# Inputs laid out contiguously for each load, q/k weights and rotary tables loaded in halves, and a new order of all work, in a two-layer conditioned transformer on eight cores

### What does this kernel compute?

```python
def layer0(x, cond, ...):
    g1, g2, s1, s2, sh1, sh2 = split(silu(cond) @ ada_w.T + ada_b, 6)
    h = ln(x) * (1.0 + s1) + sh1
    q, k, v = split3(h @ qkv_w.T + qkv_b)
    q = q * cos + rotate_half(q) * sin            # k likewise
    o = softmax(q @ k.T * scale) @ v
    x = x + (o @ proj_w.T + proj_b) * g1
    h2 = ln(x) * (1.0 + s2) + sh2
    return x + (gelu(h2 @ fc1_w.T + fc1_b) @ fc2_w.T + fc2_b) * g2

def layer1(x, cond, ...):
    shift1, scale1, shift2, scale2 = split(swiglu(cond @ w_t1 + b_t1) @ w_t2 + b_t2, 4)
    h = rmsnorm(x, g1) * (1.0 + scale1) + shift1
    x = x + mha(h, w_qkv, b_qkv, w_ao, b_ao)      # rotary on even/odd pairs, softmax
    h = rmsnorm(x, g2) * (1.0 + scale2) + shift2
    return x + swiglu(h @ w_fc + b_fc) @ w_fo + b_fo
```

### Which lines change?

Each load gets an input array of its own, laid out as one contiguous block in the shape in which it is written: rows that were broadcast to all partitions while loading are now repeated in memory, and the chunks of `w_split` lie one behind the other. The load of the q and k weights of layer 0 is split in two (k0, q0), that of the rotary tables in two by token halves (trig0, trig1). The order of the loads, the order of all pieces on every engine, and the engine of many pieces are new, and there is one warm-up piece less. The number of bytes and the arithmetic are as before.

```diff
-NWARM = 38
+NWARM = 37
...
-LOADS = ("cond_b", "cond", "x0", "x1", "ada0", "col", "eye", "qk0", "x2", "x3", "trig", "unit", "v0", "row_v", "ada1", "ada2",
-         "grow", "row", "proj0", "t1", "t2")
+LOADS = ("cond_b", "x0", "x1", "ada0", "col", "eye", "k0", "trig0", "x2", "x3", "unit", "q0", "trig1", "v0", "cond", "row_v",
+         "ada1", "ada2", "grow", "row", "proj0", "t1", "t2")
...
 ELSEWHERE = {
-    **dict.fromkeys([("high", 0, 0, 1), ("high", 0, 1, 0), ("high", 0, 1, 1), ("high", 1, 0, 0)], "dve"),
-    **dict.fromkeys([("high", 0, 0, 0)], "pool"),
...
-    **dict.fromkeys([("high_w", 12), ("high_w", 13), ("high_w", 19)], "dve"),
...
+    **dict.fromkeys([("bias", 0, 1, 0)], "dve"),
+    **dict.fromkeys([("high", 1, 0, 0), ("high", 1, 1, 0), ("high", 1, 1, 1)], "dve"),
+    **dict.fromkeys([("high", 0, 0, 1), ("high", 0, 1, 1)], "pool"),
...
+    **dict.fromkeys([("high_w", 11), ("high_w", 16)], "dve"),
+    **dict.fromkeys([("high_w", 1), ("high_w", 2), ("high_w", 4), ("high_w", 5), ("high_w", 6), ("high_w", 8),
+                      ("high_w", 12), ("high_w", 15), ("high_w", 17), ("high_w", 18), ("high_w", 19)], "pool"),
...
-    **dict.fromkeys([("low_w", 11), ("low_w", 17), ("low_w", 18), ("low_w", 19)], "dve"),
+    **dict.fromkeys([("low_w", 1), ("low_w", 8), ("low_w", 16), ("low_w", 17), ("low_w", 19)], "dve"),
...
+    **dict.fromkeys([("sine", 0, 1, 1), ("sine", 1, 0, 0)], "dve"),
...
 ORDER = {
...
-    ("act", "modulate"): (35, 420, 501,),
+    ("act", "modulate"): (42, 52, 418, 493,),
...
-    ("act", "silu"): (19,),
+    ("act", "silu"): (10,),
...
-    ("dve", "mod_0"): (32, 93,),
+    ("dve", "mod_0"): (39, 95,),
...
-    ("dve", "rows"): (24, 30, 38, 41, 333, 335, 402, 412, 417, 667,),
+    ("dve", "rows"): (12, 36, 47, 49, 329, 330, 405, 411, 416, 670,),
...
-    ("dve", "silu"): (20,),
+    ("dve", "silu"): (11,),
...
-    ("dve", "stats"): (21, 22, 33, 34, 323, 325, 397, 401, 403, 404, 486, 487, 658, 664,),
+    ("dve", "stats"): (6, 7, 44, 45, 312, 314, 401, 403, 407, 408, 477, 479, 662, 667,),
...
-    ("pe", "qk"): (36, 54, 56, 76, 423, 426, 508,),
+    ("pe", "qk"): (43, 63, 64, 79, 422, 432, 501,),
...
-        trig = sb("trig", [P, 2, L])
+        trig = sb("trig", [P, 2, 2, TH])
...
+            def fetch(engine, name):
+
+
+                to, at = target(name), loads[name]
+                if len(to.shape) == 3:
+                    at = at.rearrange("p (k n) -> p k n", k=to.shape[1])
+                return engine.dma_start(to, at)
...
-                        "cond_b": lambda: (cond_b, cond_row.partition_broadcast(P)),
...
-                        "trig": lambda: (trig[:, :, :].rearrange("p w t -> p (w t)"), rope),
-                        "qk0": lambda: [w[:, 0:PROJ[0]].rearrange("p (k n) -> p k n", k=KC)[:, :, 0:2 * C]
-                                        for w in (wf, w_f32)],
...
-                    sp.dma_start(dst, src).then_inc(loaded[name], 16)
+                    fetch(sp, name).then_inc(loaded[name], 16)
...
-                    sp.dma_start(stage[c % NSTAGE][:, :], w_split[:, c * CHUNK:(c + 1) * CHUNK]
+                    sp.dma_start(stage[c % NSTAGE][:, :], w_split[c]
                                  ).then_inc(staged[c % NSTAGE], 16)
...
                 def qk(u, op, h):
                     rooms("qk", u, op, h)
-                    pe.wait_ge(loaded["qkv1" if u else "qk0"], 16)
+                    pe.wait_ge(loaded["qkv1" if u else ("q0", "k0")[op]], 16)
...
                 def cosine(u, op, h):
-                    ve.wait_ge(loaded["trig"], 16)
+                    ve.wait_ge(loaded[f"trig{h}"], 16)
...
                 def sine(u, op, h):
                     slot, before = rope_slot(u, op, h)
-                    gp.wait_ge(loaded["trig"], 16)
+                    gp.wait_ge(loaded[f"trig{h}"], 16)
...
     w_split = np.concatenate([t(a[L0 + "fc1_w"].T), t(a[L0 + "fc2_w"].T), t(a[L1 + "w_fo"]), t(a[L1 + "w_fc"])],
-                             axis=1)
+                             axis=1).reshape(P, NCHUNK, CHUNK).transpose(1, 0, 2)
```

More of the change, by code:

```diff
@@ new lines @@
+    **dict.fromkeys([("high", 1, 0, 0), ("high", 1, 1, 0), ("high", 1, 1, 1)], "dve"),
+    **dict.fromkeys([("high", 0, 0, 1), ("high", 0, 1, 1)], "pool"),
+    **dict.fromkeys([("high_a", 0, 0, 0), ("high_a", 0, 0, 2), ("high_a", 0, 1, 1), ("high_a", 0, 1, 3),
+                      ("high_a", 1, 0, 2), ("high_a", 1, 0, 4), ("high_a", 1, 0, 5), ("high_a", 1, 0, 7)], "dve"),
+    **dict.fromkeys([("high_a", 0, 0, 1), ("high_a", 0, 1, 0), ("high_a", 0, 1, 2), ("high_a", 1, 0, 0),
+                      ("high_a", 1, 0, 1), ("high_a", 1, 0, 3), ("high_a", 1, 0, 6)], "pool"),
@@ new lines @@
+    **dict.fromkeys([("high_h", 1, 0)], "dve"),
+    **dict.fromkeys([("high_h", 0, 0), ("high_h", 0, 1)], "pool"),
+    **dict.fromkeys([("high_w", 11), ("high_w", 16)], "dve"),
+    **dict.fromkeys([("high_w", 1), ("high_w", 2), ("high_w", 4), ("high_w", 5), ("high_w", 6), ("high_w", 8),
+                      ("high_w", 12), ("high_w", 15), ("high_w", 17), ("high_w", 18), ("high_w", 19)], "pool"),
+    **dict.fromkeys([("low", 0, 0, 1), ("low", 0, 1, 0), ("low", 0, 1, 1), ("low", 1, 0, 0),
+                      ("low", 1, 1, 1)], "pool"),
@@ L122 @@
+    **dict.fromkeys([("low_a", 0, 0, 0), ("low_a", 0, 0, 1), ("low_a", 0, 1, 1), ("low_a", 0, 1, 2),
+                      ("low_a", 1, 0, 0), ("low_a", 1, 0, 1), ("low_a", 1, 0, 2), ("low_a", 1, 0, 5)], "pool"),
     **dict.fromkeys([("low_h", 0, 1)], "pool"),
-    **dict.fromkeys([("low_w", 11), ("low_w", 17), ("low_w", 18), ("low_w", 19)], "dve"),
-    **dict.fromkeys([("modulate", 0, 0, 1), ("modulate", 0, 1, 0), ("modulate", 1, 0, 0),
-                      ("modulate", 1, 1, 0)], "dve"),
+    **dict.fromkeys([("low_w", 1), ("low_w", 8), ("low_w", 16), ("low_w", 17), ("low_w", 19)], "dve"),
@@ L126 @@
+    **dict.fromkeys([("modulate", 0, 1, 0), ("modulate", 1, 0, 0), ("modulate", 1, 1, 0)], "dve"),
     **dict.fromkeys([("rows", 1, 0, 0), ("rows", 1, 0, 2), ("rows", 1, 0, 3), ("rows", 1, 1, 0)], "act"),
-    **dict.fromkeys([("scale", 1), ("scale", 3)], "pool"),
-    **dict.fromkeys([("stack", 0, 1, 1, 0), ("stack", 1, 0, 0, 0), ("stack", 1, 1, 0, 0)], "dve"),
-    **dict.fromkeys([("take", 0, 0, 1), ("take", 1, 1, 0)], "dve"),
+    **dict.fromkeys([("scale", 1), ("scale", 3), ("scale", 5), ("scale", 7), ("scale", 9)], "pool"),
@@ L130 @@
+    **dict.fromkeys([("sine", 0, 1, 1), ("sine", 1, 0, 0)], "dve"),
+    **dict.fromkeys([("stack", 0, 0, 1, 1), ("stack", 0, 1, 0, 1), ("stack", 1, 0, 0, 1),
+                      ("stack", 1, 1, 1, 1)], "dve"),
+    **dict.fromkeys([("take", 0, 0, 1), ("take", 0, 1, 0), ("take", 1, 1, 0)], "dve"),
 }
@@ L266 @@
 ORDER = {
[L267 to L272, removed]
@@ L273 @@
-    ("act", "high_w"): (120, 220,),
-    ("act", "modulate"): (35, 420, 501,),
-    ("act", "net_gate"): (103,),
-    ("act", "put"): (132, 552,),
-    ("act", "rows"): (414, 495, 499, 666,),
-    ("act", "silu"): (19,),
[L279 to L291, removed]
-    ("dve", "low_h"): (341, 674,),
-    ("dve", "low_w"): (389, 622, 642, 645,),
-    ("dve", "mod_0"): (32, 93,),
@@ L295 @@
[L295 to L303, removed]
-        607,),
@@ L314 @@
-    ("dve", "top"): (146, 165, 196, 222, 251, 274, 316, 546, 560, 577, 608,),
-    ("dve", "widen"): (71,),
[25 rows of a table removed]
[L341 to L349, removed]
@@ L350 @@
-    ("pool", "low_a"): (372, 374, 467, 473, 700, 705, 715, 718, 730,),
-    ("pool", "low_h"): (429,),
-    ("pool", "low_w"): (96, 116, 122, 140, 174, 197, 221, 277, 285, 369, 370, 472, 567, 570, 571, 574,),
-    ("pool", "root"): (23, 29, 37, 40, 324, 326, 398, 409, 410, 416, 494, 497, 663, 665,),
-    ("pool", "scale"): (224, 279,),
-    ("pool", "sel"): (44,),
-    ("pool", "sine"): (52, 64, 65, 78, 436, 439, 517,),
-    ("sp", "load"): (5, 6, 7, 8, 9, 10, 11, 12, 13, 14, 15, 17, 18, 45, 46, 48, 49, 88, 89, 90, 91, 313,),
@@ L358 @@
-    ("sp", "load_w"): (47, 92, 117, 119, 141, 142, 198, 199, 276, 278, 317, 387, 390, 391, 485, 568, 572, 580, 582, 629,),
-    ("sp", "store"): (736, 737,),
-    ("sp", "top_row"): (147, 166, 231, 232, 252, 310, 318, 578, 579, 609,),
+    ("act", "exp"): (143, 149, 150, 159, 181, 188, 193, 199, 207, 215, 221, 226, 232, 239, 246, 248, 259, 269, 271, 279, 293,
+        295, 304, 315, 318, 322, 325, 326, 349, 350, 351, 358, 573, 583, 584, 594, 596, 601, 614, 615, 616, 619,
+        633, 634, 635, 637, 644, 645,),
@@ new lines @@
+    ("act", "hidden"): (353, 356, 362, 375, 430, 437, 442, 446, 680, 685, 686, 697, 698, 709, 724, 726,),
+    ("act", "high"): (60, 89,),
+    ("act", "high_a"): (376,),
+    ("act", "high_w"): (108, 164, 294, 381, 448, 544, 557,),
+    ("act", "modulate"): (42, 52, 418, 493,),
+    ("act", "net_gate"): (97,),
+    ("act", "put"): (137, 562,),
+    ("act", "rows"): (413, 489, 490, 664,),
+    ("act", "silu"): (10,),
```

(153 more changed lines are left out.)

6 lines of the change are left out of this document (removed), and 46 rows, old and new, of the table ORDER.

### Where does the old version spend its time?

The page is one execution under the profiler, slowest core; times in us unless marked ns, Lnnn a source line. Parts: engine busy times, 40 slices in busy tenths (PEclk is TensorE's granted clock), DMA queues, the critical chain, the costliest instruction groups (busy, mean ns, idle before and its releaser), DMA issues.

```text
span 207.8 us, 4245 instructions; the slowest of 8 cores (199.5 to 207.8 us)
## 1 busy us (share of the span) xinstructions
PE 185.1 (89%) x1548; PEld 130.8 (63%) x1548; DVE 144.7 (70%) x287; ACT 91.3 (44%) x124; POOL 83.6 (40%) x101
## 2 busy tenths in 40 slices
PE   5378999798899999999998899998899999688996
PEld 4156877484454445557796599865656545358995
DVE  3553899959979998969277358888885556473432
ACT  3011345101577877688710256413315599232420
POOL 1215479279502095447412755531460021020541
PEclk9856999886999999999999999999965899999999
DMA  4899941220003003432101000200110031000001
GB/s 96 184 324 297 298 166 24 77 82 24 0 4 101 6 1 101 127 132 62 42 3 50 0 0 3 50 0 3 50 52 3 1 105 54 0 0 3 0 3 50
DMA packets 7012, 13.40 MB, mean 65 GB/s; under 512 B 1488, under 2 KB 2896, under 8 KB 6736
## 3 DMA queue, kind: packets, MB, share of 16 engines
q1 hardware_dynamic: 6992, 13.13, 21.4%
HBM read 12.83 MB, written 0.26 MB: 63 GB/s over the span
## 4 chain that ended last, share of the span: by engine, by line
PE 53%; issue 20%; DVE 14%; DMA 6%; POOL 4%; ACT 1%; SPq 1%; DVEq 0%; POOLq 0%
PE ring L869 10%; PE ps_b L892 7%; DVE top L1073 7%; PE ring L739 6%; PE ps_o L838 5%; PE ring L785 4%; PE ring L804 4%; PE ring L679 3%; DMA eye<-in_ident 3%; DMA stage<-in_w_split 3%; PE ring L768 2%; DVE pr L949 2%; PE ps_b L710 2%; PE ps_b L869 2%; POOL wl L1567 2%
## 5 line engine op out<-in xcount | busy, mean ns | idle before, releaser
L1361 ACT ACTIVATE pr<-ring 128x1024 f32<-128x1024 f32 x48 | 47.3, 1030 | 14.8 <-PE ring L804 13.5
L1073 DVE TENSOR_REDUCE top<-ring 128x2 fp32r<-128x1024 f32 (+1 forms) x48 | 48.3, 1035 | 6.6 <-PE ring L785 6.5
L785 PE MATMUL ring<-kt,qt 64*128 64x512 f32 (+1 forms) x128 | 25.2, 428 | 4.0 <-DVE turned L1050 1.5
L838 PE MATMUL ps_o<-pr,va 128*17 128x256 f32 x384 | 26.4, 382 | 1.1 <-ACT pr L1361 1.0
L1473 POOL TENSOR_TENSOR rstd<-mv,minus_half 128x1 f32<-128x1 f32 x14 | 8.3, 601 | 39.9 <-DVE mv L1016 25.6
L1567 POOL TENSOR_TENSOR wl<-stage,wh 128x512 fp32r<-128x512 f32 x16 | 21.0, 1325 | 7.5 <-ACT wh L1388 6.3
L804 PE MATMUL ring<-qt,kt 64*128 64x256 f32 x192 | 22.2, 323 | 2.0 <-DVE top L1073 1.1
L804 PEld LDWEIGHTS ring<-qt,kt 64*128 64x128 f32 x192 | 14.5, 190 | 15.1 <-DVE top L1073 5.3
L785 PEld LDWEIGHTS ring<-kt,qt 64*128 64x128 f32 x128 | 12.2, 205 | 13.9 <-issue 4.9
L679 PE MATMUL ring<-zeros 128*128 128x512 f32 x52 | 19.0, 497 | 2.2 <-DVE top L926 2.2
L1532 POOL CAST wh<-stage 128x512 fp32r<-128x512 f32 x15 | 9.5, 638 | 18.9 <-DMA stage<-in_w_split 18.6
(11 more groups left out here) (165 smaller groups left out, 371.3 us busy)
## 6 DMA issues: line engine op xcount, KB each, us to landing
stage<-in_w_split SPq DMA_DIRECT2D x20, 256.0 KB, 2.7
pr<-in_w_ada SPq DMA_DIRECT2D x2, 512.0 KB, 7.9
wf<-in_w_t SPq DMA_DIRECT2D x1, 1024.0 KB, 16.4
wf<-in_w_f SPq DMA_DIRECT2D x1, 1024.0 KB, 5.1
row<-in_rows SPq DMA_DIRECT2D x1, 640.0 KB, 11.2
qt<-top_t SPq DMA_DIRECT2D x40, 1.0 KB
xs<-in_x SPq DMA_DIRECT2D x4, 128.0 KB, 5.8
wf<-in_w_f SPq DMA_DIRECT2D x1, 512.0 KB, 9.1
```

The costliest lines, as they stand in the source:

```text
L785: last = nc.tensor.matmul(found[:, e, :], qt[rows, qh, g, a, t * P:(t + 1) * P], kt[rows, g, a, keys_of(u, c)], start=True, stop=True)
L838: last = nc.tensor.matmul(ps_o[32 * h:32 * h + HD + 1, n % 2, :], va[:, t, QUAD * g + h, :], pr[:, 2 * tp + h // 2, h % 2, s, :], start=(t ...
L1073: nc.vector.tensor_reduce(to.rearrange("p (e c) -> p e c", e=2)[:, :, a * TT + t], found_of(n, m, c), AX_X, ALU.max, negate=True).then_inc ...
L1361: nc.scalar.activation(pr[:, m].rearrange("p e s t -> p e (s t)"), pair_of("scores", n, m)[:, :, :], ACT.Exp, scale=SCALE).then_inc(signal ...
```

### How long did it take before?

| | |
|---|---|
| median time | 209.76 us (3 runs, 207.19 to 215.91) |
| profiled execution, its own time | 209.56 us |
| its span, slowest core | 207.8 us (cores 199.5 to 207.8) |
| TensorE matmul busy | 185.1 us, 89% |
| VectorE busy | 144.7 us, 70% |
| ScalarE busy | 91.3 us, 44% |
| GpSimd busy | 83.6 us, 40% |
| loads | 13.40 MB, mean 65 GB/s |

### What happened to the run time?

New time over old: 1.0487, so slower.

The changed kernel took 219.25 us (median of 4 runs, 217.47 to 220.42), the kernel before 209.15 us beside it: it is slower by 10 us, with a ratio of 1.0487 (95% interval 1.0352 to 1.0622). Its profiled execution took 217.47 us, with a span of 215.7 us on the slowest core (210.8 to 215.7).

What follows compares the result with a forecast made beforehand. It took loads and the chain from conditioning vector to first projection to bound the start, VectorE the middle of layer 0. 209.8 + 4.5 (late start) - 0.5 (warm-up) - 1.3 (redrawn order) = 212.5 us, range 206 to 217.5 us.

Steps and rivals of the forecast that it cites:

- Which load ends the wait: Start of the kernel: cond, moved from second to fifteenth load, holds up both silu, both first rows, mod_0 and the modulation.
- cond's landing: Start of the kernel: cond lands at about 15.5 us; before, the silu waiting for it ran on VectorE at 4.41 us.
- another load of the old kernel: row_v, whose queue place cond about takes: issued at 9.64 us, landed 6.7 us later, 16.3 us, less for 128 KB fewer ahead.
- How long the work behind it takes: Landing to first projection, 5.0 us: silu about 1.0, two rows 0.8, four reductions about 2.0, modulation 1.02 plus hand-over.
- The old start: First projection of layer 0 at 15.37 us before; forecast to start at 20.5 us instead, 5 us late.
- Absorption: Saturated VectorE stretch behind the first projection has no slack to absorb much; 4 to 5 us of the loss kept.
- the gain of the redrawn order: Better spread of layer 1's weight splits, with other gaps of the redrawn order, gains 1 to 2 us.
- better packing in layer 1 and other gaps: Layer 1 weight splits better spread, plus other gaps of the redrawn order: 1.3 us taken off the sum.
- a dummy less: One warm-up, two dummy matmuls, less: about 0.5 us gained.
- The low clock in layer 1: Layer 1, clock fell to 0.81, TensorE busy 17.58 of 20 us; better spread weight splits count among gains of 1 to 2 us.
- Contiguous sources: Loads: contiguous sources leave the pieces written to each partition as they were, so little is expected of them.
- The sum: Whole kernel: 209.8 + 4.5 - 0.5 - 1.3 = 212.5 us, range 206 to 217.5 us.

### Why the kernel got slower, and why the prediction missed

**The cause.** The load of the conditioning vector, 1 KB, moved from the second to the fifteenth place of the queue that all loads share. ScalarE's and VectorE's silu wait for it, and in the fixed order both normalised rows, the modulation parameters and so the first projection of layer 0 stand behind them. On the slowest core cond was issued at 7.85 instead of 1.20 us and landed 8.56 us later, at 16.41 us; before, silu's last part on ScalarE, which follows the landing, ran at 4.11 us. There the first projection started at 22.71 us instead of 15.37, and the span ended 7.9 us later. With that one load moved back and all else left changed, the kernel took 208.3 us (mean of four runs) instead of 218.7 (mean of three); with that one load moved in the old kernel, it took 219.0 (one run) instead of 209.1.

The Trainium skill says in "DMA: Bandwidth & Descriptors", section "Queues, rings and completion order", that each DMA engine consumes the descriptors of a ring in ring order. The trace agrees: on the same core that 1 KB took 2.7 us to land as second load before, 2.3 us as second load of the changed kernel, and 8.6 us as fifteenth.

**Which load ends the wait: right.** The prediction named cond, silu and the rows behind it. It put cond's landing at 15.5 us; the median over the cores of silu's last part on ScalarE, which follows it at once, is 15.1 us, with 16.43 on the slowest core. That this came so near is in part luck, as two errors offset each other: it was read off another load of the old kernel, issued at 9.64 us and landing 6.7 us later, whereas cond was issued at 7.85 us and took 8.6 us. On the slowest core 0.9 us was still missing.

**How long the work behind it takes: too small.** It gave 5.0 us from the landing to the first projection, summed over VectorE: silu, two rows, four reductions, then the modulation. The real chain left VectorE after the first row and went through TensorE: transpose, six dummy matmuls in 2.56 us, transpose. That took 22.71 - 16.41 = 6.3 us. With these dummies taken out, VectorE's reductions ended the wait as the prediction had it, and the chain was 1.5 us shorter; the median core ended about 2 us earlier, but the slowest one did not, and the kernel took 218.9 us (one run). So the loss at the start was 7.3 us and not 5: 1.3 us more by this chain and 0.9 us more by the landing.

**The old start is not what the new kernel would have had: missed.** The prediction measured the delay from 15.37 us. With cond put back to the second place, the changed kernel starts that projection at 14.04 us on the same core, and that of the second half of the tokens at 17.64 instead of 20.90. Against that the late cond costs 8.7 us and 10.7 us. Over the eight cores the medians say 21.35 - 13.45 = 7.9 us for the first and 26.6 - 17.1 = 9.5 us for the second, and 214.0 - 205.7 = 8.3 us for the spans. The step from 7.9 to 9.5 goes with TensorE's clock: in the changed kernel six of eight cores ran the first projection at half clock (3.75 instead of 1.97 us), with cond second none did, while before four did. The earlier start is not the redrawn order's own: with the old order, contiguous inputs and split loads alone the median is 13.1 us, against 13.45 with the new order and 14.3 before.

**Absorption and the gain of the redrawn order: too hopeful.** The prediction kept 4.5 of 5 us and took off 1.3 us for better packing in layer 1 and other gaps, and 0.5 us for a dummy less. None of these 2.3 us is seen. Nothing was absorbed: on the slowest core the delay against the kernel before was 7.3 us at the first projection, 7.2 us at the first product of queries and keys of layer 0, 7.5 us at the first MLP piece of layer 1 and 7.9 us at the end. And no gain shows: with cond loaded early the redrawn order took 208.3 us, 0.4% under the kernel before with an interval of 1.3% down to 0.5% up, and 0.6 us under the old order with the same inputs and early cond. It begins the MLP of layer 0 earlier (91.47 instead of 96.25 us on core 6), but the new order has four MLP pieces instead of three ahead of the last attention values of layer 0, and these come at 100.88 us against 100.73: no lead.

The low clock in layer 1, which the prediction counted among what the new order would mend, was not mended; in the traces it reached more cores. Before, the granted clock from 140 to 160 us was under 1.00 on three of eight cores (0.91, 0.76, and 0.81 on the slowest one); with the redrawn order and cond early it was 0.76 to 0.86 on all eight. In the changed kernel it fell to 0.74 or 0.75 from 160 to 180 us on six of eight, here on the slowest core (the granted clock is the third number from the end):

```profile
160.00:180.00 20.00, 18.18 (x153) 10.27 (x156) 12.33 (x26) 12.46 (x14) 4.40 (x5) 0.74 0.19 55
```

As the time goes by the slowest core, and that one had the low clock before as well, this need not show in the total; what it costs was not tested.

**Contiguous sources: right.** The prediction expected little, and with layout and split loads alone the kernel took 208.8 us against 209.1.

**The sum.** 212.5 us came from 5 us at the start, of which 4.5 were kept, and 1.8 us of gains. With 7.3 us at the start on the slowest core, nothing absorbed and no gains, 209.8 + 7.3 = 217.1 us would have been the sum. The traced execution, from which the 7.3 us are read, took 217.47 us; the median was 219.25 us. Where the further 2 us of the median come from is open: runs of one kernel lie as far apart (217.47 to 219.70 us).

### What carries over to other kernels?

A load's place in a shared queue sets its landing time, however small it is (1 KB landed 12.5 us later here for thirteen places): before a load is moved back, look up who waits for it and what stands behind that waiter in the engine's fixed order. Count a delay at the head of such a chain as kept to the end unless a measured gap can take it: here 7.3 us at the start were 7.9 us at the end, though VectorE had slack behind it. Count the dummy matmuls between the pieces of the critical chain at the clock that TensorE has there: behind the long wait here, six of them took 2.9 us instead of 1.6. And compare two orders only at points with the same work behind them; a piece that starts earlier may just have been moved ahead.
